# A state-space block with a mixture of experts: downs in native fp32, gate rows through HBM, gates moved to other engines

**Profiler page.** How to read it: one execution, slowest core, us unless ns; L and a number is a source line. 1 busy time by engine, 2 the same in 40 slices (tenths; PEclk the granted TensorE clock), 3 DMA queues, 4 the chain that set the end, 5 groups by cost and what they waited for, 6 DMA issues and landing times. The chain is left out here.

```text
span 200.5 us, 3404 instructions
## 1 busy us (share of the span) xinstructions
PE 164.2 (82%) x1097; PEld 143.2 (71%) x1097; DVE 165.9 (83%) x311; ACT 129.5 (65%) x274; POOL 123.1 (61%) x117
## 2 busy tenths in 40 slices
PE   6979666574849659988699858999998879989993
PEld 6859663454628339887699757879987768979892
DVE  5648999997999984999999999999999987104751
ACT  2373999988998799343898953489663414356520
POOL 2020399999689972676988975797897557401000
PEclk9997996995855856999979999988999997999999
DMA  2894993437543344033332442563340010001001
GB/s 65 243 305 114 217 378 128 151 86 210 166 137 81 105 155 157 6 111 119 111 84 105 161 153 57 111 206 107 105 138 19 0 56 2 2 5 52 0 3 52
DMA packets 17701, 22.35 MB, mean 111 GB/s; under 512 B 2514, under 2 KB 9618, under 8 KB 17682
## 3 DMA queue, kind: packets, MB, share of 16 engines
q1 hardware_dynamic: 17218, 21.99, 36.5%
q10 hardware_dynamic: 464, 0.14, 0.3%
HBM read 20.94 MB, written 1.18 MB: 110 GB/s over the span
## 5 line engine op out<-in xcount | busy, mean ns | idle before, releaser
L326 POOL TENSOR_TENSOR hc<-hst,c_bc 128x512 f32<-128x512 f32 x63 | 80.8, 1301 | 23.2 <-DVE hst L834 22.3
L834 DVE TENSOR_TENSOR_SCAN hst<-decay,bank 128x512 f32<-128x512 f32 x64 | 75.2, 1205 | 0.0
L653 ACT ACTIVATE decay<-delta,aneg 128x255 f32<-128x255 f32 x128 | 53.0, 495 | 3.8 <-DVE delta L801 3.1
L1138 PE MATMUL bank<-ident,hc 128*128 128x128 f32 x256 | 40.5, 302 | 2.9 <-POOL hc L326 2.9
L825 DVE TENSOR_TENSOR bank<-bank,b_bc 128x512 f32<-128x512 f32 x64 | 40.8, 682 | 0.0
L1138 PEld LDWEIGHTS bank<-ident,hc 128*128 128x128 f32 x256 | 33.0, 156 | 6.8 <-POOL hc L326 4.9
L607 ACT ACTIVATE w_dn<-bank,cols 128x256 f32<-128x256 f32 x40 | 16.8, 470 | 22.3 <-PE bank L1044 22.2
L1042 PE MATMUL bank<-xfT,w_ups 128*128 128x256 f32 x80 | 24.2, 302 | 5.2 <-ACT w_dn L607 4.8
L1042 PE MATMUL bank<-w_dns,ctxT 128*128 128x256 f32 x80 | 25.4, 318 | 0.1
L620 ACT CAST ctxT<-w_dn 128x512 fp32r<-128x512 f32 x20 | 12.3, 615 | 20.2 <-DVE w_dn L880 20.2
L345 POOL TENSOR_TENSOR w_tapsT<-w_dn,ctxT 128x512 fp32r<-128x512 f32 x15 | 19.2, 1279 | 9.6 <-ACT ctxT L620 8.8
(11 more groups left out here) (140 smaller groups left out, 288.5 us busy)
## 6 DMA issues: line engine op xcount, KB each, us to landing
c_bc<-bc_hbm SPq DMA_DIRECT2D x32, 256.0 KB, 3.2
b_bc<-bc_hbm SPq DMA_DIRECT2D x31, 256.0 KB, 3.6
x<-in_x_dram SPq DMA_DIRECT2D x2, 512.0 KB, 5.1
w_up<-in_L_ffn_w_dram SPq DMA_DIRECT2D x2, 512.0 KB, 5.8
w_dn<-in_L_ffn_w_dram SPq DMA_DIRECT2D x1, 1024.0 KB, 8.8
out_dram<-x SPq DMA_DIRECT2D x8, 128.0 KB, 1.8
ctx_nat<-in_ctx_dram SPq DMA_DIRECT2D x2, 128.0 KB, 2.6
ctx_nat<-in_ctx_dram SPq DMA_DIRECT2D x1, 256.0 KB, 4.2
```

Of the source, the lines that this page charges most:

```text
L326: return engine.tensor_tensor(chunked(hc[:, i % NP, :]), chunked(hst[:, i % NH, :]), both(c_bc[:, i // 2 % NC, i % 2, :]), ALU.mult)
L653: nc.scalar.activation(decay[:, i % NA, c, 1:L], delta[:, g, c, 1:L], ACT.Exp, scale=aneg[:, c, n:n + 1]).then_inc(s_decay, 1)
L834: nc.vector.tensor_tensor_scan(hst[:, i % NH], decay[:, i % NA].rearrange("p c l -> p (c l)"), p_dbu[i % 2][:], 0.0, ALU.mult, ALU.add).th ...
L1138: last = nc.tensor.matmul(p_sum[:, t * D + c * P:t * D + (c + 1) * P], hc[:, i % NP, c * L + t * P:c * L + (t + 1) * P], ident[:], is_tran ...
```

**Starting point.**

| | before |
|---|---|
| time, median of 3 runs | 202.3 us (202.27 to 203.55) |
| the profiled execution | 202.28 us, span 200.5 us |
| PE busy | 164.2 us (82%) |
| VectorE (DVE) busy | 165.9 us (83%) |
| ScalarE (ACT) busy | 129.5 us (65%) |
| GpSimd (POOL) busy | 123.1 us (61%) |
| mean granted TensorE clock | 0.889 |

**Computes.**

```python
def ssm(hidden_states, z, ...):                      # x = x + ssm(ctx, layernorm(x))
    x = einsum('ed,bld->bel', in_proj_w, hidden_states)
    u = silu(causal_conv4(x, conv_w) + conv_b)
    x_dbl = einsum('ke,bel->bkl', x_proj_w, u)       # dt_lo, Bm (16), Cm (16)
    delta = softplus(einsum('er,brl->bel', dt_proj_w, dt_lo) + dt_proj_b)
    A = -exp(A_log)
    def step(state, xs):
        d_t, B_t, C_t, u_t = xs
        dA = exp(d_t[..., None] * A)
        state = state * dA + (d_t * u_t)[..., None] * B_t[:, None, :]
        return (state, einsum('ben,bn->be', state, C_t))
    y = scan(step) + D * u
    return swapaxes(y * silu(z), 1, 2)

def moe(x, ...):                                     # x = x + moe(layernorm(x)); 8 experts, top 2
    logits = xf @ gate_w
    top_logits, top_idx = top_k(logits, 2)
    gates = sum(one_hot(top_idx, 8) * softmax(top_logits)[..., None], axis=1)
    h = gelu(einsum('nd,edh->neh', xf, w1) + b1)
    out_e = einsum('neh,ehd->ned', h, w2) + b2
    routed = einsum('ne,ned->nd', gates, out_e)
    shared = gelu(xf @ shared_w1 + shared_b1) @ shared_w2 + shared_b2
    return routed + shared
```

**Change tried.**

1. The five down pairs are native fp32 matmuls, without high and low parts of hidden units and down weights; the casts and subtractions that made those parts are gone.
2. For groups 0 to 2 the turned gates are copied to SBUF, written to HBM and read back as rows on all partitions (`gate_bc`). The matmuls that spread gates are gone. GpSimd multiplies the hidden units of groups 0 and 1 by them, VectorE those of group 2.
3. GpSimd makes the shares of the top two (`gate_shares`); VectorE compares the numbers of the chosen experts in one operation (`pick`), into PSUM.
4. In the last group each expert's down goes ungated to a PSUM bank of its own, and VectorE adds it to the result, multiplied by the token's gate (`mix`). Only the shared pair and the biases go to the common bank.
5. Ups take turns in two banks. The drive factor has one bank instead of two.
6. The places in the fixed programs are new on all engines; the last group has a table of its own (`ffn_last`).

The diff, cut to its core:

```diff
-        p_du = [bank[0], bank[2]]
+        p_du = bank[0]
-        p_up = bank[6]
+        p_up = [bank[6], bank[2]]
...
         def up_out(g, p):
-            return p_up if g < G - 1 else (bank[6], bank[0], bank[2], bank[3], bank[1])[p]
+            return p_up[(g * PAIR + p) % 2] if g < G - 1 or p < 2 else (bank[0], bank[3], bank[1])[p - 2]
...
+        def expert_out(e, t):
+            apart = e == NE - 1 and t == GT - 1
+            return (p_sum, p_up[1], p_up[0], bank[0], bank[3], bank[1])[2 if apart else e % 6][:, t * D:(t + 1) * D]
+        def gated(g, p):
+            return (s_gatp, g * (PAIR - 1) + p) if g < GP else (s_gat, (g - GP) * (PAIR - 1) + p)
...
# SyncE
+            def spread_gates(g):
+                sp_.wait_ge(h_grow[g], 16)
+                for q in range(PAIR - 1):
+                    if g:
+                        sp_.wait_ge(*gated(g - 1, q + 1))
+                    else:
+                        sp_.wait_ge(e_up, UPS)
+                    sp_.dma_start(gate_bc[:, q].rearrange("p (h l) -> p h l", h=2),
+                                  gate_hbm[g:g + 1, 2 * q:2 * q + 2, :].to_broadcast([P, 2, GW])).then_inc(l_gbc[q], 16)
...
# GpSimd
-            def gate_exp(g):
-                pool.wait_ge(s_gd, g + 1)
+            def gate_shares(g):
                 a, b = g * GT, (g + 1) * GT
-                nc.gpsimd.tensor_tensor(ge[:, a:b], e_base[:], gd[:, a:b], ALU.pow).then_inc(s_ge, 1)
+                pool.wait_ge(s_mx, b)
+                nc.gpsimd.tensor_tensor(gd[:, a:b], mx[:, a:b, 1], mx[:, a:b, 0], ALU.subtract).then_inc(s_route, 1)
...
+                nc.gpsimd.tensor_tensor(ge[:, a:b], e_base[:], gd[:, a:b], ALU.pow).then_inc(s_route, 1)
...
+                nc.gpsimd.tensor_scalar(gs[:, a:b], ge[:, a:b], 1.0, None, ALU.add).then_inc(s_route, 1)
...
+                nc.gpsimd.tensor_tensor(g12[:, a:b, 0], gs[:, a:b], minus_one[:], ALU.pow).then_inc(s_route, 1)
...
+                nc.gpsimd.tensor_tensor(g12[:, a:b, 1], ge[:, a:b], g12[:, a:b, 0], ALU.mult).then_inc(s_ge, 1)
...
-            def low(g, p):
-                if g < G - 1:
-                    hidden_low(nc.gpsimd, pool, g, p)
+            def gating(g, p):
+                if g < GP:
+                    pool.wait_ge(l_gbc[p - 1], 16 * (g + 1))
+                    pool.wait_ge(s_gelu, g * PAIR + p + 1)
+                    nc.gpsimd.tensor_tensor(hid32[:, p, :], hid32[:, p, :], gate_bc[:, p - 1], ALU.mult).then_inc(s_gatp, 1)
...
# ScalarE
             def gatesT_out(g):
                 act.wait_ge(s_gT, g + 1)
+                if g < G - 1:
+                    act.wait_ge(s_lg, g + 1)
+                    nc.scalar.copy(lgT[:], p_m[0:NE, 0:GW]).then_inc(s_grow, 1)
+                    act.wait_ge(s_grow, g + 1)
+                    act.dma_start(gate_hbm[g], lgT[:]).then_inc(h_grow[g], 16)
...
-            def hidden_high(g, p):
-            def weights_high(k):
...
-                limit = DS * sum(k >= first for first in (0, 6, 10, 13))
+                limit = DS * sum(k >= first for first in (0, 8, 13, 14))
...
# VectorE
             def gating(g, p):
-                dve.wait_ge(s_gbc, g * (PAIR - 1) + p)
+                if g < GP:
+                    return
                 dve.wait_ge(s_gelu, g * PAIR + p + 1)
-                nc.vector.tensor_tensor(hid32[:, p, :], hid32[:, p, :], up_out(g, p)[:], ALU.mult).then_inc(s_gat, 1)
+                dve.wait_ge(l_gbc[p - 1], 16 * (g + 1))
+                nc.vector.tensor_tensor(hid32[:, p, :], hid32[:, p, :], gate_bc[:, p - 1], ALU.mult).then_inc(s_gat, 1)
...
+            def mix(e):
+                a = (G - 1) * GT
+                dve.wait_ge(s_gates, G)
+                for t in range(GT):
+                    dve.wait_ge(s_exp, GT * e + (t + 1 if e == NE - 1 else GT))
...
+                    nc.vector.scalar_tensor_tensor(x[:, a + t, :], expert_out(e, t), gates[:, a + t, e:e + 1],
+                                                   x[:, a + t, :], ALU.mult, ALU.add).then_inc(s_mix, 1)
...
-                if (k, at) == (6, 0):
+                if (k, at) == (7, 1):
                     softplus_end(1)
-                if (k, at) == (9, 2):
+                if (k, at) == (12, 2):
                     softplus_end(2)
-                if (k, at) == (12, 1):
+                if (k, at) == (13, 1):
                     softplus_end(3)
...
# TensorE
-            def spread_gates(g, p):
...
             def down(g, p):
                 m = g * PAIR + p
-                pe.wait_ge(s_hid, m + 1)
+                if p == 0 or g == G - 1:
+                    pe.wait_ge(s_gelu, m + 1)
+                else:
+                    pe.wait_ge(*gated(g, p))
...
-                        last = split_matmul(p_acc[:, t * D:(t + 1) * D],
-                                            [part[:, m % NHID, col:col + P] for part in (hid_high, hid_low)],
-                                            [w_dns[:, r, j, :] for r in range(2)], start=(p == 0 and h == 0 and t == 0),
-                                            stop=(p == PAIR - 1 and h == 1), shared=True)
+                        o = expert_out(e, t) if own else p_acc[:, t * D:(t + 1) * D]
+                        last = nc.tensor.matmul(o, hid32[:, p, col:col + P], w_dn[:, j, :],
+                                                start=(t == 0 and h == 0 and p == 0) or (own and (t == 0 or e == NE - 1)),
+                                                stop=own or (p == PAIR - 1 and h == 1), skip_group_check=True)
```

More of the change, by code:

```diff
@@ L217, in mamba_xattn_moe_ffn @@
         s_row = sem("s_row")
+        s_grow = sem("s_grow")
+        h_grow = [sem(f"h_grow{g}") for g in range(G - 1)]
+        l_gbc = [sem(f"l_gbc{q}") for q in range(PAIR - 1)]
+        s_gatp = sem("s_gatp")
         h_row = [sem(f"h_row{g}") for g in range(G)]
@@ L311, in mamba_xattn_moe_ffn @@
         w_blocks = [(w_up[:, c, j:j + 5], w_ups[:, 0, c, j:j + 5], w_ups[:, 1, c, j:j + 5]) for j in (0, 5) for c in range(CH)]
-        w_blocks += [(w_dn[:, j:j + 2], w_dns[:, 0, j:j + 2], w_dns[:, 1, j:j + 2]) for j in range(0, HC, 2)]
         UPS = 2 * CH
-        FFN = 16
+        FFN = 61
         def weights_low(engine, queue, k):
             raw, high, low = w_blocks[k]
-            queue.wait_ge(h_up if k < UPS else h_dn, k + 1 if k < UPS else k + 1 - UPS)
-            engine.tensor_tensor(low, raw, high.bitcast(F32), ALU.subtract).then_inc(e_up if k < UPS else e_dn, 1)
+            queue.wait_ge(h_up, k + 1)
+            engine.tensor_tensor(low, raw, high.bitcast(F32), ALU.subtract).then_inc(e_up, 1)
         LAST = UNITS - 1
@@ L404, in _ @@
                     load(b2a[NE:NE + 1, :], shared_b2.rearrange("(a d) -> a d", a=1), l_b2)
+                for g in range(G - 1):
+                    if k == (g + 1) * STEPS + 10:
+                        spread_gates(g)
                 if k > 3 * STEPS and k % STEPS == 1:
                     store(k // STEPS - 3)
+            for g in range(G - 1):
+                if (g + 1) * STEPS + 10 >= N:
+                    spread_gates(g)
             for g in range(1, G):
@@ L510, in _ @@
                 setup(k)
-                for g in range(G):
+                for g in range(G - 1):
                     ffn(g, k - (g + 1) * STEPS)
+                ffn_last(k - G * STEPS)
         @block.scalar
@@ L602, in gelu @@
                 if g:
-                    act.wait_ge(s_hid, m - PAIR + 1)
-                else:
-                    act.wait_ge(e_dn, PAIR)
+                    act.wait_ge(s_dn, m - PAIR + 1)
                 for h, j in enumerate(members(p)):
@@ L656, in ffn, with ffn_last @@
             def ffn(g, r):
-                if r == 2:
+                if r == 3:
+                    norm_scale(g)
+                if r == 4:
+                    xfT_out(g)
+                    xfT_low(g)
+                    nc.scalar.preload_act_table_set("gelu_and_others")
+                    gelu(g, 0)
+                    logits_out(g)
+                if r == 6:
+                    gelu(g, 1)
+                    gelu(g, 2)
+                    gatesT_out(g)
+                    gelu(g, 3)
+                    gelu(g, 4)
+                if r == 7:
+                    if g < G - 1:
+                        nc.scalar.preload_act_table_set("natural_log_exp_and_others")
+            def ffn_last(r):
+                g = G - 1
+                if r == 0:
                     norm_scale(g)
                     xfT_out(g)
-                if r == 3:
                     xfT_low(g)
-                if r == 4:
                     logits_out(g)
-                if r == 5:
+                if r == 1:
                     nc.scalar.preload_act_table_set("gelu_and_others")
@@ L729, in setup @@
                 if k == 8:
-                    bias_high()
+                    dt_rows(3)
                 if k == 9:
-                    dt_rows(3)
-                if k == 11:
+                    softplus(2)
+                if k == 12:
```

(143 more changed lines are left out.)

288 lines of the change are left out of this document (124 added, 164 removed).

**Outcome.** Faster: a run takes 5.2% less time than it did.

The changed kernel takes 192.05 us (median of 4, 191.47 to 192.81) where the kernel before, on the same chip, takes 202.93 us (median of 4, 202.27 to 205.9). The ratio, taken without the execution of 205.9 us, is 0.948, with a 95% interval of 0.941 to 0.954: faster by about 5%. The profiled execution took 192.37 us with a span of 190.2 us.

The account below looks back on a forecast made before the run. VectorE was taken to set the pace of the scans, busy 135.78 of 141.30 us. The sum was 202.3 - 11 (scan stretch) - 2.5 (last stretch) + 1.5 (new waits), about 190 us, range 184 to 198.

Parts of the forecast that it names:

- The size of the removed work: From first to last scan: gating and top-two operations leaving VectorE, predicted as 8.4 us of its work.
- the gatings: In the stretch of scans: eight multiplications by the gates, groups 0 and 1, leave VectorE, 8 x 0.673 = 5.4 us.
- The prediction's way to slower: GpSimd or TensorE stands before late gate rows, VectorE lacks state buffers some 4 us per group: 205 us; slower 0.10.
- The shares: In the stretch of scans: top-two sum and some three smaller operations leave VectorE in three groups, together an estimated 3 us.
- The idle time of VectorE: In the stretch of scans: half of 5.5 us goes, through ScalarE's lost casts and each group's softplus placed later.
- the term for new waits: In the engines' fixed orders: new waits may return 1.5 us.
- The 2.5 us in the last group's experts: Last stretch, to the kernel's end: 2.5 us won from gate spreading, cast and subtraction between gelu and down.
- That the native downs save TensorE nothing: Down matmuls: two native passes replace three split ones, but each costs more, 517 against 297 ns, so no saving.
- The part between the last scan and the last group's experts: Behind the last scan, before the last stretch: no gain predicted, with group 2's gate rows now going through HBM.

**Why the prediction was nearly right, and which steps of it failed.**

The prediction was 190 us, from 202.3 us: 8.4 us of work leaving VectorE in the stretch of scans, half of VectorE's 5.5 us idle time there gone, 2.5 us won in the last group's experts, nothing in the part before them, and 1.5 us of new waits. Measured were 192.05 us against 202.93 us.

**The main cause of the gain is VectorE's work.** From the first to the last scan the kernel took 141.25 us before and 134.98 us changed, and VectorE's work in it fell from 135.8 to 128.3 us. With the multiplication by the gates alone put back on VectorE for groups 0 and 1 it took 136.95 us, with the making of the top-two shares alone put back 139.9 us, and with both 143.06 us and 200.18 us in all. So these two moves are worth 8.1 us in the stretch, more than its whole gain of 6.3 us; the native downs with the casts and subtractions that they save, put alone into the kernel before, left the stretch at 140.6 us.

**The size of the removed work was nearly right, its worth was not even.** Predicted were 8.4 us of VectorE's work, 7.5 us left, although the layernorm's small operations took some 1.5 us more than before. Of the two moves the larger one won less: the gatings, 5.4 us by the count of before and 6.4 us when they came back, won about 2 us, because GpSimd then stands up to 5.5 us before gate rows that come through HBM and is late with the next group's layernorm, on which VectorE waits 2.6 us. The prediction's way to slower began like this, with GpSimd standing in its fixed order before late gate rows; but there VectorE was to run out of state buffers for some 4 us in each group, and what it waited for was the layernorm, once. The shares, counted as 3 us (the prediction's own 0.9 us for each of three groups give 2.7), were worth up to 4.9 us when they came back alone. Some 2.5 us of that they did not cost in the kernel before: their product then ran beside GpSimd's and took 0.98 us instead of 0.16 us, three times.

**The idle time of VectorE is the step that failed.** Half of 5.5 us should have gone, because ScalarE loses casts and the softplus is placed later, and 1.5 us were set aside for new waits. It grew to 6.7 us. The old waits for logits and softplus, 4.8 us, did go, more than was forecast; with the native downs alone in the kernel before, and so without the casts, 3.5 us of them stayed, so it was mostly not the lost casts that removed them. What failed is the term for new waits, which measured 6.35 us: 2.6 us behind GpSimd, as said, and 3.7 us at the start of group 1. There the new places left ScalarE waiting 6 us in its order for group 3's projection, with group 1's decays behind it, and VectorE stood 3.7 us. With that one copy moved behind the decays the kernel took 188.26 us and the stretch 131.6 us. Less work on ScalarE could not remove this wait, since ScalarE did not lack time there: it stood in its order.

**The 2.5 us in the last group's experts were mis-sized: 0.6 us came.** They were to come from the gate spreading and from the cast and the subtraction between gelu and down. But TensorE was busy there for 19.61 us before, of the 19.7 us up to its last matmul, so the cast and the subtraction can have held it up only little. From the starts of its matmuls the spreading took some 2.5 us, and that is gone. Against it, a native down pair takes 1.73 us where a split one took 1.4 us, 1.6 us for five pairs, and the rest of a down pair of group 2, some 0.8 us, now runs in this part. That the native downs save TensorE nothing had been said; that they cost was not in the sum, although the rows that it read, two passes of 517 ns against three of 297 ns, pointed that way. Put alone into the kernel before they made nothing faster (201.6 and 204.5 us), and this part grew by 1.4 us. The last group's own banks seem to make up for a part of that: without them, with the gates' rows fetched through HBM, TensorE stood 2.1 us and the kernel took 193.5 to 195.0 us.

**The part between the last scan and the last group's experts was wrong: nothing was predicted, 3.4 us came.** Before, VectorE waited there 3.5 us for TensorE to spread group 2's gates, and the last group's layernorm stood behind those gatings. Now VectorE finds the rows landed: three gatings run back to back at 159.1 us and the layernorm follows. With the native downs alone put into the kernel before, this part stayed at 14.2 us, and with the last group's own banks taken out of the changed kernel it stayed at 10.8 us, so the gain comes from group 2's gate rows, from the new order, or from both. These were not taken apart. The granted clock of this part, 0.88 before and 1.00 changed, is not the reason alone: with the native downs alone it was 1.00 too.

So the sum came out within about 2 us by luck, through misses that cancel. In the spans, 0.9 us less work left VectorE, its idle time was 4.0 us above the forecast of which 1.5 us had been set aside for new waits, and the last part won 1.9 us less; the 3.4 us that had been put at nothing made up for most of this 5.3 us.

**What to carry to other kernels.**

When one engine sets the pace, count only the work that leaves it, and then look at what stands next in the order of the engine that takes the work: here 6.4 us moved to GpSimd were worth 2 us, as its late small operations stopped VectorE, while 20 us less work on GpSimd, which did not set the pace, changed the stretch of scans by no more than 0.7 us. A wait that the profile puts down to "issue" is followed by asking which engine makes the operand, and what that engine's order puts before it: one copy moved by one step shortened the stretch of scans by 3.4 us.

**What the runs showed of the hardware.**

A tiny VectorE operation can last until GpSimd's instruction beside it ends. With the shares put back on VectorE, their product of 128x2 numbers with both factors in SBUF took 0.98 us in three groups, each time ending with GpSimd's product of 128x512 (84.34 and 84.31 us in the first), and 0.16 us in the last group with GpSimd idle. In the changed kernel the offset of the layernorm, also 128x2 from SBUF, took 1.23 us beside one of GpSimd's products and 0.16 us behind the scans. The Trainium skill, "GPSIMD Engine Reference", section 8, says that GpSimd shares its SBUF interfaces with VectorE, with contention for VectorE instructions that have two SBUF inputs or use a two-port mode. The trace agrees: VectorE's scans and drives, with one operand in PSUM, kept their 1.20 and 0.68 us beside the same GpSimd products.

A native fp32 matmul of 128x128 by 256 columns took 0.43 us at the full clock (16 in 6.9 us), and the three split passes that it replaces took 0.36 us together (12 in 1.42 us, four products).
